# Pairs of features in another order, and their sums read back from HBM in twelve transfers of 117 rows instead of fifteen of 27 rows

## The chip, the cores and the metric

One core of one Trainium2 chip. The time is device microseconds of one execution; the median of three runs is compared. A profile is one more execution, recorded by the hardware profiler.

## What is computed

A recommendation model's interaction tower for 2048 samples. Each sample has 27 feature vectors of 128 floats: one dense row and 26 rows looked up in tables by `ids`. The dot products of all 351 pairs of features, and the dense row, go through a three-layer perceptron.

```
e = jnp.stack([tbl_0[ids[:, 0]], ..., tbl_25[ids[:, 25]]], axis=1)      # 2048 x 26 x 128
T = jnp.concatenate([r_dense[:, None, :], e], axis=1)                   # 2048 x 27 x 128
Z = jnp.einsum('bnd,bmd->bnm', T, T)
iu0, iu1 = jnp.triu_indices(27, k=1)
h = jnp.concatenate([Z[:, iu0, iu1], r_dense], axis=1)                  # 351 + 128
h = jnp.maximum(h @ W_top1 + b_top1, 0.0)                               # 479 x 512
h = jnp.maximum(h @ W_top2 + b_top2, 0.0)                               # 512 x 256
y = h @ W_top3                                                          # 256 x 1
```

## The kernel before

The samples go in `PASSES` = 8 passes of `NS` = 256, each of two tiles of 128. The perceptron lags one pass: pass i finds the feature vectors and dot products of its own samples, and runs the perceptron on those of pass i-1. The last pass also runs its own perceptron at the end (`last_mlp`, L845).

**Feature vectors.** Ten small tables lie in SBUF. DVE makes a one-hot matrix from the ids (`make_onehot`, L485; the ids come by SP's transfers at L295), and TensorE multiplies it with the table (`look_up`, L798, matmul L806), 16 matmuls a look-up, ten look-ups a pass. The other 16 are gathered by POOL (L439), 32 gathers a pass, and transposed by TensorE (`turn`, L795). ACT copies both into `xt` (L615, L626).

**Dot products.** `products` (L810, matmul L820) gives each sample's 27 x 27 matrix in PSUM; DVE and ACT copy them to `zb` (`take_z`, L471, L478).

**The bounce.** What layer 1 needs is pairs on the partitions and samples along the row. SP writes `zb` to the HBM tensor `bounce` (`write_bounce`, L244, issued at L247), eight transfers a pass. `bounce` is [sample group j of 4][feature n][feature m, 27 and then the first 13 again][64 samples]. SP then waits until all has landed (`bounce_in`, L362, wait at L364) and reads it back into `zs` (`read_bounce`, L250, issued at L255). `zs` has three chunks (`ZC`) of 117 rows (`ZR`), each with 256 samples, and a fourth for the dense row. A pair is (n, n + shift), shift 1 to 13, row number (shift - 1) * 27 + n. One transfer reads one shift: 27 rows, for all four groups, 256 bytes apiece, from addresses one diagonal step apart. Where a chunk ends inside a shift it is cut in two, so there are 15: 11 of 27 rows, two of 18, two of 9.

The transfers of chunks 0 and 1 count on `bounce_read[0]` (ten of them), those of chunk 2 on `bounce_read[1]` (five). ACT's `split_zs` (L665) waits for the first, copies `zs` to a PSUM bank (`copy_raw`, L662) and rounds it into `zs_hi` (L674); after one more look-up copy it does the same for the second. DVE subtracts (`zs_lo`, L525). TensorE's `layer1` (L836, matmuls L826 to L828) waits for both parts; in `last_mlp` it starts with the first part alone. In every pass `layer1` stands right behind the tenth look-up.

**SP's order in a pass** (`one_pass`, L373): three loads of ids, the bounce writes, two loads of ids, the reads, the next tile's ids and dense rows (`load_tile`), then the ids for the next pass's one-hots. In the last pass POOL takes over two of the writes and the last four reads (`POOL_READS`, L459 to L468), and SP does the rest (L400, L401).

Of the kernel before, what the change touches and what calls it, by code (L numbers as in the profile page):

```python
# [36 lines left out]
GROUP = 4  # L37
# [16 lines left out]
def dlrm_tower(nc, dense, ids, ids_rows, tables, w1, w2, b2, w3, out):  # L54
    B = dense.shape[0]
    NEMB = len(tables)
    NF = NEMB + 1
# [8 lines left out]
    SHIFTS = (NF - 1) // 2  # L66
    ZC = 3
    ZR = NF * SHIFTS // ZC
    C1, O1, O2 = ZC + 1, H1 // P, H2 // P
    QS = NS // GROUP  # L70
    HALF = P // 2
# [47 lines left out]
    with ExitStack() as ctx:  # L119
        def sb(name, shape, dt=F32):  # L120
            return ctx.enter_context(nc.sbuf_tensor(name, shape, dt))
# [16 lines left out]
        zs = sb("zs", [P, C1, NS])  # L138
# [82 lines left out]
        def i_is(i, n):  # L221
            return isinstance(i, int) and i == n

        READ = []
        for shift in range(1, SHIFTS + 1):
            at = (shift - 1) * NF
            cuts = sorted({0, NF} | {c * ZR - at for c in range(ZC) if 0 < c * ZR - at < NF})
            READ += [(shift, a, b, (at + a) % ZR, (at + a) // ZR) for a, b in zip(cuts, cuts[1:])]
        READS = [len([x for x in READ if x[4] // 2 == e]) for e in range(2)]  # L230

        WRITE = [(j, 0, NF) for j in range(GROUP)] + [(j, NF, NF + SHIFTS) for j in range(GROUP)]
        WRITES = len(WRITE)
# [7 lines left out]
        def read_before(i, e):  # L241
            return 16 * (READS[e] * i - (POOL_READS if e == 1 and i_is(i, PASSES) else 0))

        def write_bounce(eng, writes, done):  # L244
            for j, m0, m1 in writes:
                row, col = j // PAIR * HALF + j % PAIR * NF, j % PAIR * NF
                eng.dma_start(bounce[j, 0:NF, m0:m1, :], zb[row:row + NF, col:col + m1 - m0, :]  # L247
                              ).then_inc(done, 16)

        def read_bounce(eng, i, reads, done):  # L250
            flat = bounce.rearrange("j n m s -> j (n m s)")
            step = (NF + SHIFTS + 1) * QS
            for shift, n0, n1, row, chunk in reads:
                diagonal = flat[:, shift * QS:shift * QS + NF * step].rearrange("j (n x) -> n j x", x=step)
                eng.dma_start(zs[row:row + n1 - n0, chunk, :].rearrange("n (j s) -> n j s", s=QS),  # L255
                              diagonal[n0:n1, :, 0:QS]).then_inc(done[chunk // 2], 16)

        def turned(g):
            return range(g * FPB, min(NG, (g + 1) * FPB))
# [16 lines left out]
        def _(sp):  # L276
# [12 lines left out]
            def load_ids_wide(i, t):  # L289

                done = NT * i + t - SLOTS + 1
                if not isinstance(done, int) or done > 0:
                    sp.wait_ge(onehot_made, done)
                    sp.sem_inc(sp_passed, 1)
                sp.dma_start(ids_wide[:, t % SLOTS, :],  # L295
                             ids_rows[t:t + 1, bass.ds(i * NS, NS)].to_broadcast([P, NS])
                             ).then_inc(ids_wide_loaded[t % SLOTS], 16)

            def next_tile(i, k):

                sp.wait_ge(ring_full, fill_number(i, ("turn", k, TG - 1)) + 1)
                sp.sem_inc(sp_passed, 1)
                load_tile(i + 1, k)
# [47 lines left out]
            def bounce_out(i, writes):  # L351

                for e in range(2):
                    sp.wait_ge(z_taken[e], ZU * i + ZU)
                    sp.sem_inc(sp_passed, 1)
                if not (isinstance(i, int) and i == 0):
                    for e in range(2):
                        sp.wait_ge(bounce_read[e], 16 * READS[e] * i)
                        sp.sem_inc(sp_passed, 1)
                write_bounce(sp, writes, bounce_written)  # L360

            def bounce_in(i, reads):  # L362
                sp.wait_ge(bounce_written, written_before(i + 1))
                sp.sem_inc(sp_passed, 1)  # L364
                if i_is(i, PASSES - 1):
                    sp.wait_ge(pool_written, 16 * POOL_WRITES)
                if isinstance(i, int) and i == 0:
                    sp.wait_ge(bias_step, 1)
                else:
                    sp.wait_ge(zs_lo_made, 2 * i)  # L370
                read_bounce(sp, i, reads, bounce_read)

            def one_pass(i):  # L373
# [3 lines left out]
                for t in range(SLOTS + BUFS, NT):  # L377
                    load_ids_wide(i, t)
                bounce_in(i - 1, READ)
                next_tile(i, 0)  # L380
# [15 lines left out]
            for t in range(SLOTS + BUFS, NT):  # L396
                load_ids_wide(PASSES - 1, t)
            bounce_in(PASSES - 2, READ)

            bounce_out(PASSES - 1, WRITE[:-POOL_WRITES])  # L400
            bounce_in(PASSES - 1, READ[:-POOL_READS])  # L401
            for e in range(2):
# [27 lines left out]
        def _(pool):  # L430
# [30 lines left out]
            for e in range(2):  # L461
                pool.wait_ge(bounce_read[e], 16 * READS[e] * (PASSES - 1))
            write_bounce(pool, WRITE[-POOL_WRITES:], pool_written)

            pool.wait_ge(bounce_written, written_before(PASSES))
            pool.wait_ge(pool_written, 16 * POOL_WRITES)
            pool.wait_ge(zs_lo_made, 2 * (PASSES - 1))
            read_bounce(pool, PASSES - 1, READ[-POOL_READS:], [None, pool_read])  # L468

# [308 lines left out]
        def _(pe):  # L779
# [50 lines left out]
            def layer1_chunk(ps, at, o, c, first):  # L830
                kk = ZR + 1 if c == 0 else ZR if c < ZC else P
                cols = slice(o * P, (o + 1) * P)
                return split_product(ps[:, at * NS:(at + 1) * NS], w1_hi[0:kk, c, cols], w1_lo[0:kk, c, cols],
                                     zs_hi[0:kk, c, :], zs_lo[0:kk, c, :], first, c == C1 - 1)
# [152 lines left out]
```

## Time and profile before

| | us |
|---|---|
| median of 3 runs | 367.05 (367.01 to 367.88) |
| the profiled execution | 367.99 |
| its span, first to last instruction | 366.0 |
| TensorE busy | 329.8 (90%) |
| POOL busy | 246.7 (67%) |
| DVE busy | 237.7 (65%) |
| ACT busy | 174.9 (48%) |

The profiled execution's time is its span and 2.0 us around it. "Busy" leaves out register, semaphore and DMA-issuing instructions, so SP, which issues nearly all direct transfers, has no line: its instructions stand in the chain and the timeline as SPq. A wait names the engine idle, what it waited for, and how long.

### The profile page before, as it was taken

The numbers are of one execution on the slowest core, as the hardware profiler recorded it, in microseconds if no ns is written. First come the engines' busy times: TensorE is split into PE (matmuls) and PEld (weight loads), VectorE is DVE, ScalarE is ACT, GpSimd is POOL, SyncE is SP.
The fourth block names the chain that finished last, engine by engine and source line by source line (L and its number), as shares of the span: only waits on it lengthen the run. The fifth ranks groups of instructions, "written<-read, shape, count | busy, mean of one in ns | idle before, by whom it ended". The sixth has DMA issues, their size and how long they took to land.

```text
span 366.0 us, 10817 instructions
## 1 busy us (share of the span) xinstructions
PE 329.8 (90%) x4208; PEld 314.7 (86%) x4208; DVE 237.7 (65%) x194; ACT 174.9 (48%) x307; POOL 246.7 (67%) x270
## 2 busy tenths in 40 slices
PE   0777678999999999999999999999999999988576
PEld 0776578999899899999899989999899989988475
DVE  4799968968198645967297647956396738922011
ACT  3779475554345343554346253544346253752213
POOL 5777777777777777777777777777777777721200
PEclk9989999999999999999999999999999999999969
DMA  4994774645655746665465535633575746512300
GB/s 128 347 298 152 169 188 134 175 104 109 112 164 127 104 100 155 158 100 99 124 165 128 116 78 165 141 98 111 128 175 110 107 95 189 117 30 72 87 6 0
DMA packets 42640, 47.23 MB, mean 129 GB/s; under 512 B 21148, under 2 KB 34996, under 8 KB 42622
## 3 DMA queue, kind: packets, MB, share of 16 engines
q1 hardware_dynamic: 34222, 29.89, 36.2%
q0 software_dynamic: 8384, 17.09, 17.2%
q8 instruction: 12, 0.20, 0.2%
q14 instruction: 6, 0.05, 0.0%
q10 hardware_dynamic: 16, 0.01, 0.0%
HBM read 38.09 MB, written 8.86 MB: 128 GB/s over the span
## 4 chain that ended last, share of the span: by engine, by line
PE 64%; SPq 11%; DMA 10%; ACT 9%; issue 3%; DVE 2%; ACTq 0%; DVEq 0%
PE ring L806 24%; PE zps L820 14%; PE ring L826 6%; SPq L247 6%; PE ring L795 5%; PE ring L827 5%; DMA bounce<-zb 5%; PE ring L828 5%; SPq L255 4%; DMA zb<-tbl 2%; ACT xt L615 2%; DMA zs<-bounce 2%; ACT xt L626 2%; PE ring L886 2%; ACT zps L702 1%
## 5 line engine op out<-in xcount | busy, mean ns | idle before, releaser
L439 POOL DMA_INDIRECT emb<-tbl,idx x256 | 242.2, 946 | 79.8 <-issue 76.8
L492 DVE TENSOR_TENSOR onehot<-ids_wide,row_of 128x2048 fp32r<-128x2048 int32 x80 | 179.5, 2282 | 30.2 <-DMA ids_wide<-ids_rows 15.9
L806 PE MATMUL ring<-onehot,table 128*128 128x256 f32 (+1 forms) x1280 | 164.1, 288 | 18.7 <-DVE table L533 11.4
L806 PEld LDWEIGHTS ring<-onehot,table 128*128 128x128 f32 (+1 forms) x1280 | 158.4, 195 | 20.2 <-issue 11.7
L626 ACT COPY xt<-ring 128x256 f32<-128x256 f32 x80 | 54.7, 689 | 71.6 <-PE ring L806 70.0
L820 PEld LDWEIGHTS zps<-xt 128*54 128x54 f32 x2048 | 53.8, 130 | 11.9 <-ACT xt L615 3.2
L820 PE MATMUL zps<-xt 128*54 128x54 f32 x2048 | 57.7, 214 | 5.7 <-ACT xt L615 2.8
L478 DVE COPY zb<-zps 118x432 f32<-118x432 f32 x32 | 19.3, 603 | 43.5 <-PE zps L820 43.5
L615 ACT COPY xt<-ring 128x512 f32<-128x512 f32 (+1 forms) x80 | 44.7, 645 | 0.3
L826 PE MATMUL ring<-zs_hi,w_hi 117*128 117x256 f32 (+2 forms) x128 | 38.7, 302 | 5.7 <-DVE zs_lo L525 5.7
L827 PE MATMUL ring<-zs_lo,w_hi 117*128 117x256 f32 (+2 forms) x128 | 37.6, 294 | 0.0
L828 PE MATMUL ring<-zs_hi,w_lo 117*128 117x256 f32 (+2 forms) x128 | 37.0, 289 | 0.0
L795 PE MATMUL ring<-ident,emb 128*128 128x128 f32 x272 | 35.6, 275 | 0.5 <-ACT xt L615 0.5
L478 ACT COPY zb<-zps 118x432 f32<-118x432 f32 x32 | 16.6, 520 | 35.6 <-PE zps L820 34.0
L826 PEld LDWEIGHTS ring<-zs_hi,w_hi 117*128 117x128 f32 (+2 forms) x128 | 25.5, 199 | 7.2 <-issue 5.1
L795 PEld LDWEIGHTS ring<-ident,emb 128*128 128x128 f32 x272 | 30.2, 140 | 1.5 <-ACT xt L615 0.7
L828 PEld LDWEIGHTS ring<-zs_hi,w_lo 117*128 117x128 f32 (+2 forms) x128 | 25.8, 201 | 0.0
L827 PEld LDWEIGHTS ring<-zs_lo,w_hi 117*128 117x128 f32 (+2 forms) x128 | 25.6, 200 | 0.0
L632 ACT ACTIVATE h_hi<-ring 128x512 fp32r<-128x512 f32 x14 | 8.4, 598 | 34.5 <-PE ring L828 34.5
L502 DVE SCALAR_TENSOR_TENSOR h_lo<-ring,h_hi 128x512 fp32r<-128x512 f32 x14 | 9.7, 690 | 14.9 <-ACT h_hi L632 14.9
L826 PE MATMUL ring<-h_hi,w_hi 128*128 128x256 f32 x56 | 16.1, 288 | 1.4 <-DVE h_lo L502 0.8
L525 DVE TENSOR_TENSOR zs_lo<-raw_bank,zs_hi 128x512 fp32r<-128x512 f32 x14 | 9.7, 691 | 11.4 <-ACT raw_bank L662 6.9
(50 smaller groups left out, 175.7 us busy)
## 6 DMA issues: line engine op xcount, KB each, us to landing
ids_wide<-ids_rows SPq DMA_DIRECT2D x80, 128.0 KB
bounce<-zb SPq DMA_DIRECT2D x32, 182.2 KB
emb<-tbl,idx POOLq DMA_INDIRECT x256
zb<-tbl SPq DMA_DIRECT2D x7, 448.0 KB
bounce<-zb SPq DMA_DIRECT2D x30, 87.8 KB
zs<-bounce SPq DMA_DIRECT2D x84, 27.0 KB
zs<-tbl SPq DMA_DIRECT2D x3, 448.0 KB
emb<-dense SPq DMA_DIRECT2D x16, 64.0 KB
```

The lines of the kernel that those rows point to most:

```text
L247: eng.dma_start(bounce[j, 0:NF, m0:m1, :], zb[row:row + NF, col:col + m1 - m0, :]).then_inc(done, 16)
L439: pool.indirect_dma_start(emb[:, k, x, :], None, tables[f], bass.IndirectOffsetOnAxis(ap=idx[:, k, f:f + 1].bitcast(U32), axis=0),).then_i ...
L478: last = copy(zb[0:ZROWS, :, s0:s0 + UNIT], zps[e][0:ZROWS, :, 0:COLS].rearrange("p g m -> p m g"))
L492: nc.vector.tensor_tensor(onehot[:, slot_of(i, t), :, :], ids_wide[:, t % SLOTS, :].unsqueeze(1).to_broadcast([P, TC, NS]), row_of[:].unsq ...
L615: nc.scalar.copy(xt[:, k, :, fs[0]:fs[-1] + 1], ring[bank(i, what)][:, 0:len(fs) * P].rearrange("p (f s) -> p s f", f=len(fs))).then_inc(r ...
L626: nc.scalar.copy(xt[:, :, :, NG + t], ring[bank(i, what)][:, 0:NS].rearrange("p (k s) -> p k s", k=TILES)).then_inc(ring_taken, 1)
L795: last = nc.tensor.transpose(ps[:, x * P:(x + 1) * P], emb[:, k, f, :], ident[:])
L806: last = nc.tensor.matmul(ps[:, 0:NS], table[0:kk, t, h, c, :], onehot[0:kk, slot_of(i, t), c, :], start=(c == 0 and h == 0), stop=(c == T ...
L820: last = nc.tensor.matmul(zps[e][h * HALF:h * HALF + COLS, g, 0:COLS], pair, pair, start=True, stop=True)
L826: nc.tensor.matmul(ps, w_hi, x_hi, start=first, stop=False)
L827: nc.tensor.matmul(ps, w_hi, x_lo, start=False, stop=False)
L828: return nc.tensor.matmul(ps, w_lo, x_hi, start=False, stop=last_one)
```

## The change

The pair of row r becomes shift r % 13 + 1, feature r // 13: the 13 pairs of one feature n lie on 13 neighbouring partitions, and chunk c holds features 9c to 9c + 8 whole. In `bounce` the values (n, n+1) to (n, n+13) of one sample group are neighbours, 13 * 256 = 3328 bytes in a row. One transfer reads one chunk of one sample group: 9 such runs to 117 partitions, 256 bytes on each. There are 3 * 4 = 12; eight count on `bounce_read[0]`, four on `bounce_read[1]`. The bytes are the same. The rows of the first layer's weights are put in the new order on the host. The list `READ` and its length are used by SP and POOL as before, so in the last pass POOL's last four reads are the four of chunk 2, and SP has eight instead of eleven.

```diff
@@ -66,6 +66,7 @@
     ZC = 3
     ZR = NF * SHIFTS // ZC
+    ZN = NF // ZC
@@ -222,12 +223,8 @@
-        READ = []
-        for shift in range(1, SHIFTS + 1):
-            at = (shift - 1) * NF
-            cuts = sorted({0, NF} | {c * ZR - at for c in range(ZC) if 0 < c * ZR - at < NF})
-            READ += [(shift, a, b, (at + a) % ZR, (at + a) // ZR) for a, b in zip(cuts, cuts[1:])]
-        READS = [len([x for x in READ if x[4] // 2 == e]) for e in range(2)]
+        READ = [(c, j) for c in range(ZC) for j in range(GROUP)]
+        READS = [len([x for x in READ if x[0] // 2 == e]) for e in range(2)]
@@ -250,10 +247,11 @@
-            for shift, n0, n1, row, chunk in reads:
-                diagonal = flat[:, shift * QS:shift * QS + NF * step].rearrange("j (n x) -> n j x", x=step)
-                eng.dma_start(zs[row:row + n1 - n0, chunk, :].rearrange("n (j s) -> n j s", s=QS),
-                              diagonal[n0:n1, :, 0:QS]).then_inc(done[chunk // 2], 16)
+            for chunk, j in reads:
+                diagonal = flat[j, QS:QS + NF * step].rearrange("(n x) -> n x", x=step)
+                eng.dma_start(zs[0:ZR, chunk, j * QS:(j + 1) * QS],
+                              diagonal[chunk * ZN:(chunk + 1) * ZN, 0:SHIFTS * QS].rearrange("n (h s) -> n h s", s=QS)
+                              ).then_inc(done[chunk // 2], 16)
@@ -966,7 +964,7 @@
-        shift, a = row // n + 1, row % n
+        shift, a = row % (n // 2) + 1, row // (n // 2)
```

## Rows read from the trace of the kernel before

**Rows 1.** The page: busy time of the engines, share of the span, instructions.

```profile
PE 329.8 (90%) x4208; PEld 314.7 (86%) x4208; DVE 237.7 (65%) x194; ACT 174.9 (48%) x307; POOL 246.7 (67%) x270
```

**Rows 2.** The page: the chain that ended last, by engine.

```profile
PE 64%; SPq 11%; DMA 10%; ACT 9%; issue 3%; DVE 2%; ACTq 0%; DVEq 0%
```

**Rows 3.** Timeline of SP: start, us of the group, instructions; pass 2, the last.

```profile
111.75 5.62 SPq L255 DMA_DIRECT2D zs<-bounce  x15
...
343.70 4.14 SPq L255 DMA_DIRECT2D zs<-bounce  x11
```

**Rows 4.** Waits of TensorE, passes 1 to 6: us in total, times, longest.

```profile
PE ring L826 <- DVE zs_lo L525: 1.1, 2, 0.7
```

**Rows 5.** Timeline of TensorE where layer 1 begins: passes 1, 2, 4, 5.

```profile
73.57 5.99 PE L806 MATMUL ring<-onehot,table 128*128 128x256 f32 x48
79.64 0.39 PE L826 MATMUL ring<-zs_hi,w_hi 118*128 118x256 f32 x1
...
114.24 5.99 PE L806 MATMUL ring<-onehot,table 128*128 128x256 f32 x48
120.88 0.39 PE L826 MATMUL ring<-zs_hi,w_hi 118*128 118x256 f32 x1 [0.65 <-DVE zs_lo L525]
...
198.78 2.68 PE L806 MATMUL ring<-onehot,table 128*128 128x256 f32 x21
201.30 0.28 PE L826 MATMUL ring<-zs_hi,w_hi 118*128 118x256 f32 x1
...
235.68 5.99 PE L806 MATMUL ring<-onehot,table 128*128 128x256 f32 x48
242.09 0.39 PE L826 MATMUL ring<-zs_hi,w_hi 118*128 118x256 f32 x1 [0.42 <-DVE zs_lo L525]
```

**Rows 6.** Chain, passes 2 and 5: start of the last issue on it, us to landing.

```profile
115.13 1.94 DMA zs<-bounce
...
238.23 1.88 DMA zs<-bounce
```

**Rows 7.** Timeline of DVE, pass 4: the second part of zs_lo.

```profile
199.83 0.69 DVE L525 TENSOR_TENSOR zs_lo<-raw_bank,zs_hi 128x512 fp32r<-128x512 f32 x1 [1.02 <-ACT raw_bank L662]
```

**Rows 8.** Chain, last pass: issues of the reads, landing, ACT, DVE, TensorE.

```profile
346.29 0.34 SPq L255
...
347.13 1.65 DMA zs<-bounce
...
348.80 0.63 ACT zs_hi L674
...
349.45 0.70 DVE zs_lo L525
...
350.29 0.55 PE ring L826
```

**Rows 9.** Issues of one line, SP's and POOL's: duration ns min/median/max.

```profile
L255 SPq DMA_DIRECT2D zs<-bounce x116: 278/338/1326, 70.5 to 347.5; - x116
L255 POOL DMA_DIRECT2D zs<-bounce x4: 614/623/676, 343.9 to 345.7; - x4
...
L295 SPq DMA_DIRECT2D ids_wide<-ids_rows x80: 327/333/1752, 1.2 to 308.9; - x80
...
L247 SPq DMA_DIRECT2D bounce<-zb x62: 275/598/2237, 60.5 to 338.5; - x62
```

**Rows 10.** Stretches: us, busy time by engine (x instructions), PEclk, DMA share, GB/s.

```profile
345.00:350.00 5.00, 0.71 (x4) 0.08 (x1) 0.55 (x1) 1.73 (x3) 1.36 (x3) 0.92 0.30 67
...
350.30:356.00 5.70, 5.70 (x27) 5.70 (x28) 0.45 (x1) 0.00 (x0) 0.00 (x0) 0.50 0.00 0
356.10:358.50 2.40, 2.40 (x22) 2.40 (x21) 0.85 (x2) 1.13 (x3) 0.00 (x0) 1.00 0.00 0
```

**Rows 11.** Timelines of POOL and TensorE: last gather; transposes of the last pass.

```profile
322.50 0.95 POOL L439 DMA_INDIRECT emb<-tbl,idx  x1 [0.30 <-issue]
...
327.00 2.08 PE L795 MATMUL ring<-ident,emb 128*128 128x128 f32 x17
```

## The prediction, as it was put on record

> **What bounds the kernel now.** I read the page first: TensorE is busy for 329.8 of 366.0 us, no other engine for more than 246.7 [rows 1]. So in the steady passes the question about any other work is only whether TensorE waits for it. But the chain of work that ended last has 11% of SP's queue and 10% of DMA in it beside 64% of TensorE [rows 2]. The chain in order of time shows where: in passes 1, 2 and 5 and in the last it leaves TensorE at the end of the dot products, runs through SP's bounce writes, their landing, the reads, ACT and DVE, and comes back at layer 1. The part that the change touches is the last stretch of that.
>
> How near the two ways are shows where layer 1 begins. The waits of TensorE in passes 1 to 6 have two for `zs_lo`, 1.1 us in all [rows 4]. In pass 4 nothing is waited for: the first matmul of layer 1 starts 0.16 us before the modelled end of the look-ups (198.78 + 2.68 = 201.46 against 201.30) and lasts 0.28 us, so it ends 0.12 us behind them. In pass 2 the look-ups end at 114.24 + 5.99 = 120.23 and that matmul at 120.88 + 0.39 = 121.27: 0.92 us later than 120.23 + 0.12. In the same way pass 5 loses 242.48 - 241.79 = 0.69 us, and pass 1 loses 80.03 - 79.68 = 0.35 us [rows 5]. Together **1.96 us**; passes 3, 4 and 6 lose nothing. In pass 4 the operand was ready at 199.83 + 0.69 = 200.52, 0.8 us ahead of use [rows 5, 7]. At the end the wait is bare: TensorE has nothing else to do, and each tenth that the reads take less is a tenth off the time, up to layer 1's start at 350.29 [rows 8].
>
> **Three issues fewer on SP.** Fifteen reads take SP 5.62 us in pass 2, eleven take 4.14 in the last: 0.375 us each [rows 3]. An issue itself lasts 0.338 us at the median [rows 9]. Is this pace that of the issuing or of the data? Between 345 and 350 us the DMA engines are 0.30 busy at 67 GB/s, and only bounce reads run: 0.30 * 16 * 5 = 24 us of engine time for 335 KB, which is 1309 pieces of 256 bytes, 18 ns each [rows 10]. A transfer of 108 pieces thus needs 2.0 us of engine time; the sixteen engines have 6.0 in 0.375 us. With a third of them it would still keep up. So SP's issuing sets the pace, and I charge the reads by number.
>
> The price of one new issue is not in the trace. Its neighbours: 0.338 us for the old reads, 0.333 for a load to 128 partitions of one row each, 0.598 for the bounce writes, which are far larger (182 and 88 KB against 29) and queue behind their own data [rows 9]. The new one writes 117 rows in a simpler pattern than 27 by 4, so it is nearest to the first two: I take 0.338, a pace of 0.375. Ends kept for the range: 0.33 and 0.60. The pieces go from 108 to 117 a transfer, and stay 1404 a pass; 117 * 18 ns = 2.1 us of engine time, no bound. Reading 3328 bytes in a row in place of 256 may help or hurt a little; the landings, 1.65 to 1.94 us after the issue [rows 6, 8], I leave as they are.
>
> "DMA: Bandwidth & Descriptors" of the Trainium skill speaks against this in its section "Issuing engines are not separate DMA queues": the time to initiate a DMA is usually small relative to the DMA itself. By it the 1404 pieces would set the pace and the three fewer issues would give nothing; here the issues fill the stretch, so the trace disagrees.
>
> **What arrives earlier.** In a steady pass the first part (chunks 0 and 1) takes eight issues for ten, so its landing is 2 * 0.375 = 0.75 us earlier; the second is complete after twelve for fifteen, 1.13 us earlier. In pass 5 and pass 1 the chain hangs on the last issue, so 1.13 covers the 0.69 and 0.35 lost. In pass 2 it hangs on the tenth issue (115.13 is nine paces behind 111.75) [rows 3, 6], then on ACT's five operations: 0.75 to 0.8 of the 0.92 come back through the chain, and 0.1 us at most remains. I count 0.35 + 0.8 + 0.69 = **1.84 us** for the steady passes. What is late next there is TensorE itself.
>
> In the last pass the first part gates alone. It hangs on the tenth issue at 347.13; the eighth stands at 346.29 [rows 8]: **0.84 us**. Behind it ACT's 0.63 and DVE's 0.70 are the same. The second part comes from POOL, whose four issues take 0.62 us each [rows 9] from 343.9 on; it is needed only 24 matmuls later, 24 * 0.21 = 5 us at the low clock, so even twice that price stays hidden.
>
> SP's queue behind the reads (the next tile's ids and dense rows, the ids for the next one-hots) moves forward by 1.1 us and can only help: I cost it at nothing. POOL's last gather is issued by 323.45 and its data used from 327.00 on [rows 11]; TensorE comes there 1.84 us sooner, at 325.2, and the last gathered feature is the seventeenth transpose, near 327. A landing of some 2 us as for the other transfers still holds. If it did not, a few tenths of the 1.84 would be lost. The reordering of the pairs changes no matmul and no count of rows.
>
> **Sum.** 1.84 + 0.84 = 2.7 us. The profiled execution would go from 367.99 to 365.3, its span from 366.0 to 363.3. The median of the runs lies 0.9 us under the profiled one, and I take 2.7 off it: 367.05 - 2.7 = **364.4 us** (363.7 to 365.3 for this case alone, since the stalls of 0.3 to 0.9 us may stand in other passes in another execution).
>
> **The clock.** Between 350.3 and 356.0 TensorE's granted clock is 0.50, its 1.2 GHz level, after the idle time before layer 1; from 356.1 on it is 1.00, 2.4 GHz. 27 matmuls took 5.70 us where 22 took 2.40 [rows 10]: 0.21 against 0.11 each, so the low level costs 27 * 0.10 = 2.7 us. Whether it comes back sooner when the idle time is 0.8 us shorter the trace can't tell; it is the largest unknown above my sum.
>
> "TensorE: Matmul & The Clock Gate", Part 1, of the Trainium skill says that the point of such a change differs between runs of one kernel.
>
> **Rivals.**
> (a) Faster than that: the low clock ends earlier, or part of it does. Half of the 2.7 us gives 363.0, all of it 361.7. For it: less idle time ahead. Against: TensorE still idles nearly 4 us. I take 362.8.
> (b) Nothing that can be measured: the stalls of passes 1, 2 and 5 are made up by something else (they were small and the writes' landing varies), or landings grow by what the issues save. Only the end's 0.84 or less is left: 366.2 to 367.05. For it: 1.84 of the 2.7 rest on three near ties. Against: each stall names `zs_lo`, and the chain behind it has the reads in it.
> (c) Slower: the new transfer costs more than the old, because its source and destination have different shapes, or because it goes through few DMA engines. It decides at 5.62 / 12 = 0.47 us a transfer. At the 0.60 of the writes the twelve take 7.2 us, 1.6 more than now. Passes 1, 2 and 5 would lose 1.6 each, passes 3, 4 and 6 what goes over a lead of about 1.0, 0.6 each; at the end eight cost 4.8 for 3.75, 1.1 more. 4.8 + 1.8 + 1.1 = 7.7: 374.8 us. In this case alone, few engines: 2.1 us of engine time stays under 0.375 only with six or more, under 0.47 with five or more [rows 10]. That all goes through one engine would give 2.1 us a transfer, far above 400 us in all.
> A page rule bears on (c): by the same page, section "Why a DMA increments its semaphore by 16 and not by 1", a transfer uses the largest number up to 16 that divides both slowest dimensions, 9 for 27 rows and 9 again for 9 runs to 117 rows; no row here shows the number.
> (d) The change does not do what it says, because the pattern is broken up again into more or other pieces: the count of issues in the profile tells. It ends in (b) or (c).
>
> **Chances.** Forecast 0.56, (a) 0.12, (b) 0.20, (c) with (d) 0.12. The measurement tells 0.3%, 1.1 us, from no change: below 365.95 is faster, above 368.15 slower. The forecast and (a) are faster: 0.68; same 0.20; slower 0.12. For the range I leave out (c) and the far end of (a): 362.3 to 366.9.
>
> **What would show it.** Right: twelve issues in 4.5 us in SP's timeline, 0.375 apart; eight in the last pass in 3.0; `zs_lo` gone from TensorE's waits but for the last pass, there 3.7 us for 4.6; the first layer-1 matmul of each pass 0.12 us behind the look-ups; POOL's gathers still without waits. Wrong: issues of 0.4 us and more, landings beyond 2.5 us, a new wait of TensorE for a transpose or for `xt`, or a clock below 1.00 for another length of time at the end.

## The result: 9% slower

| us | before | changed |
|---|---|---|
| median of the runs (4 each) | 367.03 | 399.00 |
| the profiled execution's span | 366.0 | 394.6 |

The ratio is 1.089 (95% interval 1.084 to 1.093). I had forecast 364.4, faster. The changed kernel's profiled execution was the shortest of its four (397.31 us) and that of the kernel before was no shorter than the runs beside it (367.99 us), so the spans differ by 28.6 us where the medians differ by 32.0. One run of the kernel before (371.11 us) and one of experiment 8 (370.59 us) were in a slower state of the chip and are left out of the ratios below.

The page of the changed kernel, the lines that answer to [rows 1, 2]:

```profile
PE 339.2 (86%) x4208; PEld 323.4 (82%) x4208; DVE 238.2 (60%) x194; ACT 174.0 (44%) x307; POOL 246.9 (63%) x270
...
PEclk9989999989999899989999799999999899989969
...
PE 40%; SPq 27%; DMA 15%; ACT 10%; issue 4%; DVE 3%; ACTq 0%; DVEq 0%
```

The work is the same on every engine, but SP's queue has gone from 11% to 27% of the chain that ended last, and TensorE from 64% to 40%. SP's timeline (start, us of the group, number of instructions), passes 2 and 3 and the last, against [rows 3]:

```profile
114.59 9.42 SPq L252 DMA_DIRECT2D zs<-bounce  x12
...
158.56 9.43 SPq L252 DMA_DIRECT2D zs<-bounce  x12
...
370.75 6.26 SPq L252 DMA_DIRECT2D zs<-bounce  x8
```

There are twelve reads, as the change says, but they take 9.42 us where fifteen took 5.62: 0.785 us apart instead of 0.375. The view of the line (duration ns min/median/max), against [rows 9]:

```profile
L252 SPq DMA_DIRECT2D zs<-bounce x92: 737/737/909, 69.9 to 376.3; - x92
L252 POOL DMA_DIRECT2D zs<-bounce x4: 597/612/649, 370.9 to 372.7; - x4
```

The least and the median are both 737 ns: this is no queue that is full now and then but a price that SP pays each time. POOL's issues of the same shape cost what they did, 0.61 against 0.62 us. The last issue on the chain of pass 2 (start, us to landing), against [rows 6], lands later by what the issue itself has grown by, 0.4 us:

```profile
123.28 2.35 DMA zs<-bounce
```

TensorE's timeline where layer 1 begins, passes 1, 2, 3 and the last, against [rows 5, 8]:

```profile
82.90 0.52 PE L824 MATMUL ring<-zs_hi,w_hi 118*128 118x256 f32 x1 [3.16 <-DVE zs_lo L523]
...
127.60 0.58 PE L824 MATMUL ring<-zs_hi,w_hi 118*128 118x256 f32 x1 [2.82 <-DVE zs_lo L523]
...
171.48 0.39 PE L824 MATMUL ring<-zs_hi,w_hi 118*128 118x256 f32 x1 [2.12 <-DVE zs_lo L523]
...
379.97 0.55 PE L824 MATMUL ring<-zs_hi,w_hi 118*128 118x256 f32 x1 [7.08 <-DVE zs_lo L523]
```

Every pass now waits for `zs_lo`, 2.0 to 3.2 us in the steady ones and 7.1 in the last. TensorE's waits give the sum:

```profile
PE ring L824 <- DVE zs_lo L523: 23.1, 7, 7.1
```

Before it was 5.7 us in 3 waits, so 17.4 us of the 28.6 us by which the span grew are bare waiting for `zs_lo`:

```profile
PE ring L826 <- DVE zs_lo L525: 5.7, 3, 4.6
```

Most of the rest is TensorE's clock. Stretches of the changed kernel (columns as in [rows 10]), pass 2 to 3 and the first microseconds of layer 1 in pass 2:

```profile
127.60:171.90 44.30, 42.11 (x529) 40.37 (x530) 27.60 (x20) 18.75 (x34) 30.61 (x33) 0.96 0.48 115
...
127.60:131.00 3.40, 3.40 (x16) 3.40 (x17) 1.79 (x1) 0.25 (x1) 2.49 (x4) 0.53 0.22 77
131.00:135.00 4.00, 4.00 (x84) 3.81 (x83) 2.70 (x4) 1.12 (x2) 3.08 (x4) 1.00 0.56 92
```

The same stretch of the kernel before:

```profile
120.88:161.09 40.21, 40.14 (x527) 38.60 (x528) 27.42 (x20) 18.18 (x33) 30.28 (x33) 1.00 0.61 127
```

A pass has become 4.1 us longer. Of that 2.1 us are the wait at its end (44.30 - 42.11 idle, against 0.07), and TensorE is busy 2.0 us longer for the same matmuls: behind the idle time its granted clock is near the 1.2 GHz level for some 3.4 us (0.53), then 1.00 again.

The page divides the 28.6 us: with as many matmuls TensorE is busy for 9.4 us more (339.2 against 329.8) and idle for 19.2 us more. The 9.4 us fit the clock. Over the whole span the mean granted clock fell from 0.986 to 0.955; at one level of 1 and one of 0.5 that is 2 * 0.014 * 366.0 = 10 us at the low level before and 2 * 0.045 * 394.6 = 36 us now, and some 25 us more at half speed cost at most 13 us of work. Of the idle time 17.4 us is the wait for `zs_lo`, and 1.7 us comes by a second path, which the prediction has no term for.

In the last pass layer 1 of the samples before does not stand right behind the tenth look-up, as it does in the steady passes, but behind the dot products. There ACT waits for the late reads (1.98 and 1.33 us; 0.19 us in the kernel before) ahead of the last copies into `xt`, and TensorE waits for these copies at the start of the dot products. Before and changed:

```profile
323.47 3.60 PE L820 MATMUL zps<-xt 128*54 128x54 f32 x128 [0.76 <-ACT xt L626]
...
349.31 4.94 PE L818 MATMUL zps<-xt 128*54 128x54 f32 x128 [2.43 <-ACT xt L624]
```

### The profile page after: what moved, and what is told of

It reads as the page before. It is cut to its first block, busy times and chain, and to the rows that moved or that the text cites. A ratio compares the mean times of both kernels' runs of the same rounds, so it can differ in the third digit from the quotient of the medians.

```text
span 394.6 us, 10793 instructions
## 1 busy us (share of the span) xinstructions
PE 339.2 (86%) x4208; PEld 323.4 (82%) x4208; DVE 238.2 (60%) x194; ACT 174.0 (44%) x307; POOL 246.9 (63%) x270
## 4 chain that ended last, share of the span: by engine, by line
PE 40%; SPq 27%; DMA 15%; ACT 10%; issue 4%; DVE 3%; ACTq 0%; DVEq 0%
SPq L252 16%; PE zps L818 13%; SPq L244 10%; DMA bounce<-zb 9%; PE ring L824 7%; PE ring L825 6%; PE ring L826 6%; DMA zs<-bounce 5%; PE ring L793 3%; PE ring L804 3%; DMA zb<-tbl 2%; ACT xt L613 2%; ACT xt L624 2%; PE ring L884 1%; ACT zb L476 1%
## 5 line engine op out<-in xcount | busy, mean ns | idle before, releaser
L624 ACT COPY xt<-ring 128x256 f32<-128x256 f32 x80 | 53.7, 691 | 66.4 <-PE ring L804 64.3
L818 PEld LDWEIGHTS zps<-xt 128*54 128x54 f32 x2048 | 55.6, 134 | 13.5 <-ACT xt L624 3.6
L818 PE MATMUL zps<-xt 128*54 128x54 f32 x2048 | 59.5, 218 | 7.4 <-ACT xt L624 3.2
L824 PE MATMUL ring<-zs_hi,w_hi 117*128 117x256 f32 (+2 forms) x128 | 42.5, 332 | 23.1 <-DVE zs_lo L523 23.1
L824 PEld LDWEIGHTS ring<-zs_hi,w_hi 117*128 117x128 f32 (+2 forms) x128 | 29.0, 227 | 25.2 <-DVE zs_lo L523 17.2
L825 PE MATMUL ring<-zs_lo,w_hi 117*128 117x256 f32 (+2 forms) x128 | 40.8, 318 | 0.0
L826 PE MATMUL ring<-zs_hi,w_lo 117*128 117x256 f32 (+2 forms) x128 | 40.2, 314 | 0.0
L826 PEld LDWEIGHTS ring<-zs_hi,w_lo 117*128 117x128 f32 (+2 forms) x128 | 29.2, 228 | 0.0
L825 PEld LDWEIGHTS ring<-zs_lo,w_hi 117*128 117x128 f32 (+2 forms) x128 | 29.1, 228 | 0.0
```

Source lines behind the costliest of these rows:

```text
L624: nc.scalar.copy(xt[:, :, :, NG + t], ring[bank(i, what)][:, 0:NS].rearrange("p (k s) -> p k s", k=TILES)).then_inc(ring_taken, 1)
L818: last = nc.tensor.matmul(zps[e][h * HALF:h * HALF + COLS, g, 0:COLS], pair, pair, start=True, stop=True)
L824: nc.tensor.matmul(ps, w_hi, x_hi, start=first, stop=False)
L825: nc.tensor.matmul(ps, w_hi, x_lo, start=False, stop=False)
L826: return nc.tensor.matmul(ps, w_lo, x_hi, start=False, stop=last_one)
```

## The experiments

Two questions: is SP's time on the reads the whole cause, and what in the new transfer makes it dear?

**1. As much time on SP, in the old shape.** In the kernel before, each 27-row read is cut in two:

```diff
+        READ = [y for s, a, b, r, c in READ
+                for y in ([(s, a, a + 9, r, c), (s, a + 9, b, r + 9, c)] if b - a == NF else [(s, a, b, r, c)])]
-        POOL_WRITES, POOL_READS = 2, 4
+        POOL_WRITES, POOL_READS = 2, 8
```

> The kernel before with every 27-row read cut into 9 and 18 rows: 26 transfers a pass (17 and 9) in the old shape, POOL's share of the last pass being eight. At 0.365 us each SP spends about 9.5 us on a pass's reads, as the changed kernel does with twelve (9.42 us). If the time that SP spends on the reads is all that cost the changed kernel 32 us, this one comes to 395 to 401 us; if the new access pattern or later landings cost as well, it stays clearly lower, 385 us or less.

Measured: 400.52 us median of 4 runs, 395.16 to 400.90, ratio 1.088 (1.077 to 1.099). SP's timeline, pass 2 and the last:

```profile
113.68 9.50 SPq L257 DMA_DIRECT2D zs<-bounce  x26
...
372.91 6.59 SPq L257 DMA_DIRECT2D zs<-bounce  x18
```

TensorE's timeline where layer 1 begins in pass 2:

```profile
126.52 0.39 PE L828 MATMUL ring<-zs_hi,w_hi 118*128 118x256 f32 x1 [1.89 <-DVE zs_lo L527]
```

26 cheap issues take the 9.5 us of twelve dear ones, and the kernel takes the changed kernel's time. From SP's first read to layer 1 it is 126.52 - 113.68 = 12.8 us in pass 2, and 12.7 to 12.9 in all six steady passes; the changed kernel has 12.9 to 13.0. So the new access pattern, its pieces and their landing cost at most 0.3 us a pass beyond SP's time. The medians alone would say less, as the interval of the ratio is some 8 us wide.

**2. Fewer issues at the old price.** In the kernel before, three reads are left out, and with them 18% of the data:

```diff
+        READ = [x for x in READ if x[0] > 2 and (x[0], x[4]) != (9, 2)]
```

> The kernel before with three of its fifteen reads left out (shifts 1 and 2 and the nine-row piece of shift 9), so that 12 transfers a pass remain, eight and four, in the old shape; 63 of the 351 sums are not read. My prediction's sum said that twelve issues at 0.375 us give 1.84 us in the steady passes and 0.84 us at the end: 364.4 us. If the stalls of the steady passes are only random near ties, 366.2 us.

Measured: 365.80 us median of 12 runs, 363.37 to 367.69, ratio 0.997 (0.994 to 1.001). Its profile has what I had drawn for the changed kernel. SP's timeline, pass 2 and the last, and TensorE's waits:

```profile
109.39 4.50 SPq L256 DMA_DIRECT2D zs<-bounce  x12
...
341.79 2.92 SPq L256 DMA_DIRECT2D zs<-bounce  x8
```

```profile
PE ring L827 <- DVE zs_lo L526: 3.7, 1, 3.7
```

Twelve issues in 4.5 us, no wait for `zs_lo` but the last one, and that 3.7 us for 4.6. The profiled span is 362.9, 3.1 below that of the kernel before, but the medians differ by 1.2 us only. The interval goes from 2.3 us faster to 0.3 us slower: it holds zero, it falls just short of the 2.7 us of my sum, and its middle is nearer to the case with the end's 0.84 us alone. The profile shows each step of the sum; the medians show no gain that is clear of noise. One reason why the steady passes' share is hard to see: by the timelines the time from the end of the dot products to SP's first read, which the change does not touch, is anything from 10.8 to 12.8 us in the six steady passes of the kernel before, and from 9.9 to 13.1 us here. That is more spread than the stalls of 0.35 to 0.92 us that I added up.

**3. An even source.** The changed kernel with every row's piece at one even step, so that source and destination both are 117 equal steps:

```diff
-                diagonal = flat[j, QS:QS + NF * step].rearrange("(n x) -> n x", x=step)
+                diagonal = flat[j, chunk * ZR * 2 * QS:(chunk + 1) * ZR * 2 * QS].rearrange("(r x) -> r x", x=2 * QS)
...
-                              diagonal[chunk * ZN:(chunk + 1) * ZN, 0:SHIFTS * QS].rearrange("n (h s) -> n h s", s=QS)
+                              diagonal[:, 0:QS]
```

> The changed kernel, still twelve transfers of 117 rows by one sample group, but each row's 256 bytes come from one even step of 512 bytes in the HBM tensor instead of 9 runs of 13 neighbours; the sums read are thus the wrong ones. Theory A (the two sides have different shapes, 9 by 13 against 117, and SP pays 0.74 us for such an instruction): the issue falls to about 0.34 us and the time to below 370 us. Theory B (the price is that of 117 rows, or of a row count that suits few DMA engines): the issue stays at 0.74 us and the time near 399 us.

Measured: 367.04 us, one run. (Single runs tell the price of an issue; the time of the kernel before itself lies anywhere from 364.3 to 369.7 us.) The line's issues, and SP's timeline in pass 2:

```profile
L252 SPq DMA_DIRECT2D zs<-bounce x92: 300/377/1245, 69.9 to 346.3; - x92
```

```profile
110.33 5.00 SPq L252 DMA_DIRECT2D zs<-bounce  x12
```

Same number, same 117 rows, same bytes, half the price: 0.377 us. So 117 rows by themselves are not dear, and the way in which the 9 by 13 pieces meet 117 rows is. Theory A stands, B falls. Even here twelve take 5.0 us for the 4.5 that I reckoned, since a 117-row issue is 0.04 us above the old one.

**4. The other order of the two levels.** Shift outermost, feature innermost, 13 by 9 (`"n (h s) -> h n s"`, and the weights' rows to match):

> The changed kernel with the rows of a chunk in the other order, shift outermost and feature innermost: the source is 13 steps by 9 steps, the destination 117 rows, the weights' rows follow. Theory A (different shapes cost): 0.74 us an issue, about 399 us. If the price goes with the number of outer steps of the source, 13 against 9, it is near 1.0 us; if it were set by the number of DMA engines used, more engines would lower it and the time.

Measured: 407.19 us, one run.

```profile
L252 SPq DMA_DIRECT2D zs<-bounce x92: 771/772/1338, 70.8 to 386.9; - x92
```

0.772 us against 0.737, not 1.0: the price hardly follows the number of outer steps. The time is 8 us above the changed kernel's. Of that the twelve issues make 0.4 us a pass, some 3 in all. The reads also start later behind the dot products, 4.6 us in the sum of the six steady passes, and why they do is open. Both together are what TensorE's waits for `zs_lo` have grown by, from 23.1 to 29.9 us.

**5. Fewer rows.** 117, 81, 54 and 27 rows by sample group:

```diff
+                hn = (13, 9, 6, 3)[j]
-                eng.dma_start(zs[0:ZR, chunk, j * QS:(j + 1) * QS],
+                eng.dma_start(zs[0:ZN * hn, chunk, j * QS:(j + 1) * QS],
-                              ... 0:SHIFTS * QS].rearrange("n (h s) -> n h s", s=QS)
+                              ... 0:hn * QS].rearrange("n (h s) -> n h s", s=QS)
```

> The changed kernel, twelve transfers, but those of sample group 0 read 13 pairs of each of the nine features, of group 1 nine, of group 2 six and of group 3 three: 117, 81, 54 and 27 rows; the other sums are not read. All keep two unequal sides. If the price of an issue goes by rows, at 0.338 us for none to 0.737 for 117, they take about 0.74, 0.61, 0.52 and 0.43 us; if an unequal shape costs a fixed amount, all take 0.74 us.

Measured: 397.96 us, one run.

```profile
L253 SPq DMA_DIRECT2D zs<-bounce x92: 736/741/1168, 69.4 to 377.4; - x92
```

No issue is below 736 ns, the 27-row ones among them. The price does not go by rows, and the first of the two expectations was wrong. With 279 of each chunk's 468 pieces (60%) the time stays within the changed kernel's own 397.31 to 400.30 us: the amount of data has no part in it that this run can show.

**6. No long runs.** The 13 pieces of a feature lie 512 bytes apart:

```diff
-                diagonal = flat[j, QS:QS + NF * step].rearrange("(n x) -> n x", x=step)
+                diagonal = flat[j, 0:NF * (2 * SHIFTS + 1) * QS].rearrange("(n x) -> n x", x=(2 * SHIFTS + 1) * QS)
...
-                              ... 0:SHIFTS * QS].rearrange("n (h s) -> n h s", s=QS)
+                              ... 0:2 * SHIFTS * QS].rearrange("n (h s) -> n h s", s=2 * QS)[:, :, 0:QS]
```

> The changed kernel with the 13 pieces of a feature 512 bytes apart instead of touching, and the nine features 6912 bytes apart; the sums read are the wrong ones. The shapes stay 9 by 13 against 117, the runs of 3328 bytes are gone. Theory A (shapes): 0.74 us an issue and 399 us. If the long run on one side, cut into 256-byte rows on the other, is what costs: 0.34 to 0.38 us.

Measured: 398.24 us, one run.

```profile
L252 SPq DMA_DIRECT2D zs<-bounce x92: 737/737/1135, 69.6 to 376.8; - x92
```

737 ns again. It is not that a run of 3328 bytes is cut up.

**7. Unequal the other way round.** The kernel before, to 27 rows by four groups, from an even source of 108 pieces:

```diff
-                diagonal = flat[:, shift * QS:shift * QS + NF * step].rearrange("j (n x) -> n j x", x=step)
+                diagonal = flat[0, shift * QS:shift * QS + GROUP * NF * 2 * QS].rearrange("(r x) -> r x", x=2 * QS)
...
-                              diagonal[n0:n1, :, 0:QS]).then_inc(done[chunk // 2], 16)
+                              diagonal[GROUP * n0:GROUP * n1, 0:QS]).then_inc(done[chunk // 2], 16)
```

> The kernel before, fifteen transfers to 27 rows by four sample groups, but the source is one even step of 512 bytes, 108 pieces; the sums read are the wrong ones. The unequal side is now the destination, two levels against one. Theory A (two sides that don't step alike cost) says an issue well above 0.34 us, about 0.7, and a time of 400 us or more. If only an uneven source costs, it stays at 0.34 to 0.38 us and 367 us.

Measured: 422.07 us, one run.

```profile
L255 SPq DMA_DIRECT2D zs<-bounce x116: 736/753/1109, 69.9 to 401.6; - x116
```

```profile
117.22 11.96 SPq L255 DMA_DIRECT2D zs<-bounce  x15
```

Now the destination has the two levels and the source one, and the cheap issue of [rows 9] has become the dear one. So neither two levels (27 by 4 on both sides cost 0.338) nor one (117 on both sides, 0.377) is dear, but two against one, on whichever side. In every dear transfer the outermost counts of the sides differ too (9 or 13 against the number of rows, 108 against 27). No run has two levels on both sides with unequal counts, so these two ways to say it are not told apart.

**8. A version to beat both.** The seven runs say: keep the old shape and take issues from SP. In the last pass, where the wait is bare, SP issues seven reads, ACT three, POOL five:

```diff
-        POOL_WRITES, POOL_READS = 2, 4
+        POOL_WRITES, POOL_READS, ACT_READS = 2, 5, 3
-            bounce_in(PASSES - 1, READ[:-POOL_READS])
+            bounce_in(PASSES - 1, READ[:-POOL_READS - ACT_READS])
...
+                        if what[0] == "l2":
+                            act.wait_ge(bounce_written, written_before(PASSES))
+                            act.wait_ge(pool_written, 16 * POOL_WRITES)
+                            act.wait_ge(zs_lo_made, 2 * (PASSES - 1))
+                            read_bounce(act, i, READ[-POOL_READS - ACT_READS:-POOL_READS], bounce_read)
```

> The kernel before, where in the last pass SP issues seven reads, ACT three (behind the second layer's activation) and POOL the five of chunk 2. All are correct reads in the old shape. If the end is bound by SP's issuing, the first part lands 1.1 us sooner and the time falls by about 1.1 us to 365.9; if ACT's issues are late or dearer, no change.

Measured: 365.46 us median of 12 runs, 364.40 to 370.59, ratio 0.998 (0.994 to 1.002). The last pass in SP's and in TensorE's timeline:

```profile
342.21 2.60 SPq L255 DMA_DIRECT2D zs<-bounce  x7
```

```profile
347.96 0.55 PE L831 MATMUL ring<-zs_hi,w_hi 118*128 118x256 f32 x1 [3.57 <-DVE zs_lo L525]
```

From SP's first read to layer 1 it is 5.75 us for the 6.59 of [rows 3, 8], 0.84 us less for 1.1 expected. That is less than the measurement can tell from no change: the interval holds both.

## Why the prediction was wrong

**What failed is one term of the sum: the price of one new issue.** I took 0.338 us, "in a simpler pattern than 27 by 4, so it is nearest to the first two", with 0.60 as the upper end. It is 0.737, and the twelve reads of a pass take 9.42 us where I forecast 4.5 and the kernel before took 5.62. The reason was wrong as well: I looked at how simple the destination is, and what counts in the runs is whether both sides split into the same levels. All three neighbours in [rows 9] were transfers whose sides do; the trace of before had not one that doesn't, so its rows could not bound this price from above, and I treated 0.60, a price made of queueing, as if they could. Experiments 3 to 7 show the price and what it follows. Nor did the stated range hold that end: at 0.60 I had reckoned 374.8 us myself, and the range stopped at 366.9.

**The price explains most of the miss, and two more terms were left out.** Rival (c) had the mechanism, "its source and destination have different shapes", and its point of decision, 0.47 us a transfer. Reckoned as there at the measured price: twelve take 9.4 us for 5.6, 3.8 more, which gives passes 1, 2 and 5 3.8 each, passes 3, 4 and 6 some 2.8, and the end 8 * 0.785 - 3.75 = 2.5. That is 22 us, 389 us, for 399.0 measured. The stretch from SP's first read to layer 1 did grow by 3.9 us in pass 2, from 9.13 to 13.01, and the end by 2.5, from 4.6 to 7.1. But the waits grew by 17.4 us and not by 22, because the reads started sooner behind the dot products, which I had held constant. The last dot products on the chain in pass 2 (start, us), before and changed:

```profile
97.25 1.76 PE zps L820 x64
...
101.81 1.76 PE zps L818 x64
```

From their end to SP's first read it is 12.7 us before and 11.0 us changed; over the six steady passes 5.0 us less, by the timelines. What shortens it is open. The two terms left out are the clock, 9.4 us more of busy time on the page, and the second path through ACT's copies in the last pass, 1.7 us. That path is also one of my own signs of being wrong, "a new wait of TensorE" for `xt`. I gave (c) 0.12 and left it out of the range.

**SP's issuing sets the pace, not the data:** right. 18 ns a piece left room, and experiment 5, with 60% of the pieces, takes the same time within the spread of the runs. The rule of the Trainium skill that I set against the trace ("DMA: Bandwidth & Descriptors", section "Issuing engines are not separate DMA queues", the initiating time usually small beside the transfer) speaks of one transfer, and one transfer here agrees with it: 0.34 of the 1.94 us from issue to landing before, 0.74 of 2.35 us now. My "the trace disagrees" went too far. What the rule does not exclude, and both kernels show, is a train of small transfers on one queue at the pace of its issues.

**Fewer DMA engines,** the other half of (c): no sign of it. The landings have grown by no more than the issue itself, and experiment 1 reaches the same time with the old pieces. No run counts the engines that a transfer uses.

**The gain at equal price,** 2.7 us: experiment 2 shows each of its steps in the profile (4.5 us for the reads, no steady wait for `zs_lo`, 3.7 us for 4.6 at the end) and a median 1.2 us lower with an interval that holds zero. So this sum was too high or can't be resolved; single stalls of 0.3 to 0.9 us, read from one execution, were not worth counting in full. Rival (b), which said so, was closer there. The 0.3% that I took for what the measurement tells was too fine: even twelve runs against seventeen left an interval of 0.7%.

**The clock at the end,** my largest unknown, shows no order with the length of the wait in the rows: over the first 5.7 us of the last layer 1 it is 0.50 after 4.6 us of waiting (kernel before), 0.60 after 3.7 us (experiment 2) and 0.70 after 7.1 us (changed kernel).

**The cover of POOL and of the ids' loads** did not matter: TensorE has no wait for a gather in the changed kernel either.

Open: why two levels against one cost SP 0.4 us. The runs show that the price is the same for 27 and 117 rows, nearly the same on both sides, and not paid by POOL's issues; not where inside the issue it goes. Why 13 by 9 costs 0.035 us more than 9 by 13 is open too.

## What to carry to other kernels

Count transfers only together with their shape: write down for each the steps of the source and of the destination, and if they do not split into the same levels, charge SP 0.74 us for it instead of 0.34, at 27 rows as at 117. Merging fifteen transfers into twelve can pay only while the sides stay alike, and even then experiments 2 and 3 show no gain that can be measured. By the paces here, 0.375 against 0.785 us, two equal transfers in place of an unequal one would cost SP no more; that is an estimate. And when a trace has no instance of a new form, the nearest row bounds nothing: a chain with no slack, as here where three of six passes already waited, deserves the slow rival inside the range. A wait of TensorE's can be paid twice, once as idle time and once as low clock behind it. And follow a late operand through every engine that waits for it: here ACT's queue carried the delay on to copies that have nothing to do with the reads.

## What I had not expected of the hardware

An issue of SP's whose two sides differ in levels takes 736 to 741 ns with 27 as with 117 rows, with touching and with separate pieces, 753 ns with the sides exchanged and 772 ns with the two levels exchanged; one with equal sides takes 338 ns (27 by 4) or 377 ns (117). POOL's issues take 0.61 us for the unequal shape and 0.62 for 27 by 4; for the even 117 rows they took 0.53:

```profile
L252 POOL DMA_DIRECT2D zs<-bounce x4: 528/530/538, 343.6 to 345.2; - x4
```

The second price of a wait: in five of the six steady passes of the changed kernel the low clock stood at the start of layer 1, right behind the wait. The stretches of 3.4 us from there on, passes 4 and 5, and the next 3.4 us of pass 4:

```profile
216.60:220.00 3.40, 3.38 (x16) 3.38 (x17) 1.77 (x1) 0.27 (x1) 2.49 (x4) 0.50 0.27 80
...
220.00:223.40 3.40, 3.40 (x48) 3.18 (x49) 1.14 (x2) 0.60 (x1) 2.65 (x3) 0.57 0.39 95
...
261.90:265.30 3.40, 3.40 (x40) 3.27 (x42) 1.55 (x1) 0.49 (x2) 2.48 (x4) 1.00 0.29 73
```

In pass 4 the granted clock is 0.50 after a wait of 3.1 us, and still 0.57 in the stretch behind that; in pass 5, after 1.98 us, it is 1.00, and 40 matmuls go through for 16. In the kernel before no steady pass had it.
